# Expert FFN: bias and activation in four ScalarE operations from PSUM, gate on VectorE

**Profile.** One profiled execution on the slowest core, in us unless ns is written; L12 is line 12 of the kernel. 1 busy time (PEld: TensorE's weight loads), 2 busy tenths in 40 slices (PEclk: granted clock), 3 DMA queues, 4 the chain that ended last, 5 costly groups with the idle time before them and its releaser, 6 DMA issues.

```text
span 370.4 us, 7610 instructions
## 1 busy us (share of the span) xinstructions
PE 304.7 (82%) x2031; PEld 244.5 (66%) x2031; DVE 254.8 (69%) x832; ACT 177.6 (48%) x393; POOL 177.1 (48%) x190
## 2 busy tenths in 40 slices
PE   7998777299999999677888999985649999999900
PEld 4775522299999999423556666542339999999900
DVE  4326768577777776166988676888866777777635
ACT  3040502367776776302557671465525666666500
POOL 4223377777765555761100000347777765555520
PEclk9557566589999999879899999999868999999975
DMA  5990011344233201499000000001144333320148
GB/s 157 309 234 2 15 44 45 80 107 119 88 104 94 65 28 36 118 348 270 2 0 3 0 3 0 0 25 44 59 103 110 104 87 100 79 53 22 39 105 236
DMA packets 39353, 31.82 MB, mean 86 GB/s; under 512 B 5528, under 2 KB 33144, under 8 KB 39312
## 3 DMA queue, kind: packets, MB, share of 16 engines
q1 hardware_dynamic: 29052, 20.10, 20.7%
q0 software_dynamic: 4544, 8.54, 6.9%
q10 hardware_dynamic: 5716, 2.69, 2.8%
HBM read 20.52 MB, written 11.70 MB: 87 GB/s over the span
## 4 chain that ended last, share of the span: by engine, by line
PE 61%; DVE 17%; DMA 6%; POOL 5%; issue 5%; ACT 3%; SPq 1%; ACTq 0%; DVEq 0%; POOLq 0%
PE bank L650 20%; PE bank L662 18%; POOL sent L432 4%; DMA back<-contrib 3%; PE bank L690 3%; PE bank L707 3%; PE bank L473 2%; PE bank L640 2%; PE bank L681 2%; ACT nan_junk L952 1%; PE bank L760 1%; DVE sc L1367 1%; PE bank L757 1%; PE bank L485 1%; DMA x_sb<-in_x 1%
## 5 line engine op out<-in xcount | busy, mean ns | idle before, releaser
L420 POOL DMA_INDIRECT contrib<-y_out,xs x78 | 80.8, 1036 | 51.2 <-ACT y_out L929 42.4
L650 PE MATMUL bank<-xT,staged 128*128 128x128 f32 x624 | 86.0, 283 | 2.2 <-DVE staged L1297 2.2
L662 PE MATMUL bank<-w,hid 128*128 x624 | 83.7, 278 | 1.3 <-ACT hid L924 1.3
L650 PEld LDWEIGHTS bank<-xT,staged 128*128 128x128 f32 x624 | 79.3, 199 | 2.6 <-issue 2.6
L662 PEld LDWEIGHTS bank<-w,hid 128*128 128x128 f32 x624 | 76.8, 194 | 1.7 <-issue 1.6
L1307 DVE TENSOR_TENSOR hid<-bank,staged 128x512 f32<-128x512 f32 x78 | 53.9, 692 | 34.8 <-PE bank L650 34.1
L432 POOL DMA_INDIRECT sent<-row,slot x64 | 62.7, 980 | 31.1 <-issue 17.8
L924 ACT ACTIVATE hid<-hid 128x512 f32<-128x512 f32 x78 | 49.2, 630 | 38.9 <-DVE hid L1307 33.7
L473 PE MATMUL bank<-nothing 128*128 128x512 bf16 x139 | 44.5, 464 | 4.6 <-POOL back L439 3.5
L1297 DVE COPY staged<-table 128x646 f32 (+1 forms) x78 | 41.3, 529 | 8.8 <-issue 4.5
L929 ACT ACTIVATE y_out<-y_raw,xs 128x128 f32<-128x128 f32 x78 | 31.3, 401 | 17.1 <-DVE y_raw L1317 11.0
(11 more groups left out here) (232 smaller groups left out, 420.7 us busy)
## 6 DMA issues: line engine op xcount, KB each, us to landing
xs<-sent SPq DMA_DIRECT2D x78, 66.0 KB, 2.0
table<-in_L_ffn_fc_w SPq DMA_DIRECT2D x1, 2048.0 KB, 8.7
back<-contrib SPq DMA_DIRECT2D x8, 256.0 KB, 5.5
back<-contrib ACTq DMA_DIRECT2D x8, 256.0 KB, 6.4
table<-in_L_ffn_we SPq DMA_DIRECT2D x1, 2048.0 KB, 12.7
contrib<-y_out,xs POOLq DMA_INDIRECT x78
sent<-pad_tile SPq DMA_DIRECT2D x18, 66.0 KB
sent<-row,slot POOLq DMA_INDIRECT x64, 2.3
```

Source lines behind the costliest of these rows:

```text
L420: pool.indirect_dma_start(out=contrib[l], out_offset=bass.IndirectOffsetOnAxis(ap=xs[:, j, AT_DEST:AT_DEST + 1].bitcast(I32), axis=0), in_ ...
L650: m = mm(bank[2 + h][:, P * f:P * (f + 1)], staged[:, j % STAGED, P * f:P * (f + 1)], xT[:, h, :], start=True, stop=True)
L662: m = mm(bank[4 + h][:, 0:D], hid[:, h, P * f:P * (f + 1)], w2[:, one(e), f, :].rearrange("p o d -> p (o d)"), start=(f == 0), stop=(f == ...
```

**Old kernel.**

| | before |
|---|---|
| three runs, us | 372.44, 373.35, 370.25 (median 372.44) |
| profiled execution, its own time, us | 372.18 |
| its span, us | 370.4 |
| mean granted TensorE clock | 0.87 |
| FFN of layer 0, first and last `up`, us | 72.2 to 146.3 |
| FFN of layer 1, last `up`, us | 349.7 |

**Computes.**

```python
# layer 0
a = jax.nn.gelu(hdn @ fc1_w[e] + fc1_b[e], approximate=True)     # hdn: layernorm with ln_w[e], ln_b[e]
y = a @ fc2_w[e] + fc2_b[e]
out = out + y * comb[:, e:e + 1]
# layer 1
h = jax.nn.silu(jnp.einsum('nd,edh->enh', xt, we1) + be1[:, None, :])
eo = jnp.einsum('enh,ehd->end', h, we2) + be2[:, None, :]
y = xt + jnp.einsum('ne,end->nd', w, eo)
```

**Modification.** ScalarE waits for `up` and `staged` itself and runs four activations per tile, each on one 128x128 chunk of the PSUM bank with that chunk's bias column, into `hid`. VectorE no longer adds the first bias; after `down` it adds the second bias and then multiplies by the gate. `up` waits for `hid_ready` in place of `hid_biased`. VectorE's order per tile was `add_b1(j)`, `stage(j + 2)`, `add_b2(j - 1)`, and is `stage(j + 2)`, `finish(j)`.

```diff
@@ TensorE, up(j)
                     if j >= 2:
-                        pe.wait_ge(sem("hid_biased"), before + j - 1)
+                        pe.wait_ge(sem("hid_ready"), before + j - 1)
@@ ScalarE, ffn
                 def activate(j):
-                    act.wait_ge(sem("hid_biased"), before + j + 1)
-                    s.activation(hid[:, j % 2, :], hid[:, j % 2, :], func).then_inc(sem("hid_ready"), 1)
-
-                def apply_gate(j):
-
-                    act.wait_ge(sem("y_biased"), before + j + 1)
-                    s.activation(y_out[:, j, :], y_raw[:, j % 2, :], ACT.Copy, scale=xs[:, j, AT_GATE:AT_GATE + 1]).then_inc(sem("y_gated"), 1)
+                    h, q = j % 2, j % STAGED
+                    act.wait_ge(sem("up_done"), before + j + 1)
+                    act.wait_ge(sem("staged"), before + j + 1)
+                    if j >= 2:
+                        act.wait_ge(sem("down_done"), before + j - 1)
+                    for f in range(FC):
+                        m = s.activation(hid[:, h, P * f:P * (f + 1)], bank[2 + h][:, P * f:P * (f + 1)], func,
+                                         bias=staged[:, q, AT_B1 + f:AT_B1 + f + 1])
+                    m.then_inc(sem("hid_ready"), 1)
 
                 copy_xT(0)
-                for j in range(FFN_TILES + 1):
+                for j in range(FFN_TILES):
                     if j + 1 < FFN_TILES:
                         copy_xT(j + 1)
-                    if j < FFN_TILES:
-                        activate(j)
-                    if j >= 1:
-                        apply_gate(j - 1)
+                    activate(j)
@@ VectorE, ffn
-                def add_b1(j):
-
-                    h = j % 2
-                    dve.wait_ge(sem("up_done"), before + j + 1)
-                    dve.wait_ge(sem("staged"), before + j + 1)
-                    if j >= 2:
-                        dve.wait_ge(sem("down_done"), before + j - 1)
-                    v.tensor_tensor(hid[:, h, :].rearrange("p (f q) -> p f q", f=FC), bank[2 + h][:, :].rearrange("p (f q) -> p f q", f=FC),
-                                    staged[:, j % STAGED, AT_B1:AT_B2].unsqueeze(2).broadcast_to([P, FC, P]), ALU.add)\
-                        .then_inc(sem("hid_biased"), 1)
-
-                def add_b2(j):
+                def finish(j):
 
                     h = j % 2
                     dve.wait_ge(sem("down_done"), before + j + 1)
-                    if j >= 2:
-                        dve.wait_ge(sem("y_gated"), before + j - 1)
+                    dve.wait_ge(sem("staged"), before + j + 1)
                     v.tensor_tensor(y_raw[:, h, :], bank[4 + h][:, 0:D], staged[:, j % STAGED, AT_B2:AT_NORM], ALU.add)\
                         .then_inc(sem("y_biased"), 1)
+                    dve.wait_ge(sem("y_biased"), before + j + 1)
+                    v.tensor_scalar(y_out[:, j, :], y_raw[:, h, :], xs[:, j, AT_GATE:AT_GATE + 1], None, ALU.mult).then_inc(sem("y_gated"), 1)
 
                 stage(0)
                 stage(1)
-                for j in range(FFN_TILES + 1):
-                    if j < FFN_TILES:
-                        add_b1(j)
+                for j in range(FFN_TILES):
                     if j + 2 < FFN_TILES:
                         stage(j + 2)
-                    if j >= 1:
-                        add_b2(j - 1)
+                    finish(j)
```

**Effect.** New time over old: 1.038, so slower.

The changed kernel took 388.23 us, median of five runs (384.63 to 393.18), against 370.3 us before (five runs). The ratio is 1.038, 95% interval 1.032 to 1.044: slower by 3.8%. Two of the changed kernel's five runs (392.55 and 393.18 us) were in a slower state of the chip, and the ratios in this document leave such runs out, while the medians keep them. The profiled execution took 388.23 us with a span of 386.4 us, against 372.18 and 370.4 before.

A forecast was written before the change was run, and what follows sets the result against it. The prediction took TensorE's 1.89 us per tile as the pace, with layer 0's loop at 3.95 us against 3.79 costing 0.08 us a tile, 3 us in 39 tiles: likeliest 374 us, range 370 to 379.5.

The forecast's parts named there:

- TensorE sets the pace before, and savings elsewhere save nothing: Both FFN stretches: TensorE runs back to back, 1.89 us per tile; ScalarE and VectorE savings save no time unless waits turn to them.
- Neither ScalarE nor VectorE becomes the limit by sum: FFN, per tile: five starts on ScalarE total 1.75 us and VectorE needs 1.1 us, both under TensorE's 1.89.
- the prediction's bound: ScalarE's new activations: at most 0.35 us from one start to the next, drawn from rows of earlier activations.
- The loop in layer 0 through table copy, ScalarE's copy, activations and `down`: Layer 0, down(j-1) to the end of down(j+1): 3.95 us against two periods of 3.79, costing 0.08 us a tile.
- its 3 us: Layer 0's FFN: the predicted loss over 39 tiles, at 0.08 us a tile; nothing with shorter activations.
- Layer 1 stays at 1.89 us a tile: Second layer's FFN: its copy waits for no table, so the tile period stays at 1.89 us.
- The rival named, PSUM activations that do not overlap, 389 us: ScalarE, both layers: 2.2 and about 2.0 us per tile, costing 16 us in all, 389 us; no separate chance given.

**Why the prediction was wrong.**

A tile of the FFN is two groups of eight matmul instructions on TensorE, `up` and `down`; before them VectorE copies the expert's table two tiles ahead, and ScalarE copies the tile's transposed rows. A length of an FFN is that from its first `up` to its last `down` in one profiled execution.

The prediction said 374 us, a small loss, in the range 370 to 379.5. Measured: 388.23, slower by 3.8%.

**Main cause.** The change lets VectorE copy the expert table for tile j+2 only after it has waited for `down(j-1)` and finished that tile, and layer 0's copy of tile j+2 on ScalarE, and with it `up(j+2)`, waits for that table. So a loop of 4.51 us through VectorE, ScalarE and TensorE sets two tiles, where TensorE alone needs 3.79. Layer 0's FFN went from 76.6 to 89.4 us, which is 12.8 of the 16.0 us of span. With the table copy for tile j+2 put back ahead of the finish of tile j-1 on VectorE, and all else of the change kept, layer 0's FFN took 76.4 us and the kernel 370.0 us, as before the change.

**TensorE sets the pace before, and savings elsewhere save nothing: right.** With the order put back the kernel has VectorE's lighter work and is at 0.997 of the kernel before (0.992 to 1.001), which cannot be told from no difference.

**Neither ScalarE nor VectorE becomes the limit by sum: right.** With the order put back, TensorE was busy in all of the 30 us from 110 to 140, ScalarE in 23.9 and VectorE in 17.3. The new activation took 369 ns and four took 1.13 us, so each starts 0.254 us after the last; the prediction's bound was 0.35. The Trainium skill, "ScalarE: Activation LUTs", section "What ACT_TABLE_LOAD costs", gives 280 ns plus 0.833 ns a column for an activation with a bias pointer, an estimate of 387 ns for 128 columns, and an overlap of about 93 ns between neighbours. The trace has 369 ns and (369 - 254) = 115 ns, so these activations were a little faster than the page's figures, and the measurement decides. With one activation of 128x512 in place of the four, the first bias left out, the kernel took 387.2 us, and layer 0's FFN got 1.1 us shorter.

**The loop in layer 0 through table copy, ScalarE's copy, activations and `down`: right in its links, wrong in its sum.** This is the step that failed. The prediction summed 3.95 us; the trace has 4.51 (from the second bias at 123.86 us to the next at 128.37):

| term | predicted, us | in the trace, us |
|---|---|---|
| second bias | 0.28 | 0.29 |
| multiply | 0.30 | 0.28 |
| from the multiply to the table copy: register read and what follows it | not counted | 0.47 |
| table copy | 0.53 | 0.50 |
| ScalarE's copy, to the first activation | 0.35 | 0.36 |
| four activations | 1.40 | 1.13 |
| `down` | 0.89 | 1.15 |
| hand-overs | 0.20 | 0.33 |
| sum | 3.95 | 4.51 |

The excess over two tiles of TensorE was put at 0.16 us a round and is 0.72. The largest missing term is the register read, which is no row among the busy groups: the expert number is loaded into a register (0.30 us), followed by 0.19 us of register arithmetic and 0.02 of range check in VectorE's sequencer. The load starts with the multiply and is hidden behind it but for its last 0.03 us; the arithmetic, the check, 0.06 us of the sequencer for the copy itself and the short gaps between them make up the rest of the 0.47. Before the change all of this ran while VectorE added the first bias, and the table copy stood right behind that add:

```profile
127.81 0.69 DVE L1307 TENSOR_TENSOR hid<-bank,staged 128x512 f32<-128x512 f32 x1 [0.45 <-PE bank L650]
...
128.56 0.50 DVE L1297 COPY staged<-table 128x646 f32 x1
```

The change took the add away and put a wait for `down` ahead of the read. With the read alone moved ahead of that wait, layer 0's FFN took 79.4 us and the kernel 378.3 us: 10.0 of the 12.8 us came back. Its round took 3.95 us, the very sum of the prediction, and the 2.8 us left are about its 3 us; that they agree is in part luck, as two errors of size cancel. `down` was counted at 0.89 us, the distance of one group from the next on a TensorE that never waits. To its own end it took 1.06 us even there, and 1.15 where it came after a wait, as in this loop. The activations were put 0.27 us too long, which hid that. This row is from the kernel before:

```profile
125.71 1.06 PE L662 MATMUL bank<-w,hid 128*128 x8
```

The Trainium skill, "DMA: Bandwidth & Descriptors", section "Latency and other measured facts", gives a floor of about 600 ns for a `tensor_load`. In this trace the load by itself took 300 to 317 ns from 100 to 140 us, and about 0.52 us with the register work behind it; the measurement decides.

**A leg was missing, at no cost here.** TensorE runs `up(j+2)` ahead of `down(j+1)`, so the table copy holds `down` up by this way too. Both legs end within 0.15 us of each other, which is why fewer activations gave back only 1.1 us.

**Layer 1 stays at 1.89 us a tile: nearly right,** it lost 0.7 us in 39 tiles. The reason given, that its copy waits for no table, was tested: with the changed kernel's order and layer 0's copy made plain as well (the norm's scale and bias left out) layer 0's FFN took 78.5 us and layer 1's 78.4.

**The rival named, PSUM activations that do not overlap, 389 us: wrong,** although its time lies beside the measured one. They overlap (0.254 us from one start to the next, each 0.369 long), and ahead of layer 0's copies ScalarE waited 28.4 us in all for the table copy. A mechanism that gives the right time is not thereby the cause.

**How the parts share it.** The order moved alone, in the kernel before, cost layer 0's FFN 3.9 us (80.5; the kernel 377.9 us). The change with its multiply put back on ScalarE cost 8.3 us (84.9; the kernel 383.2 us), all of it 12.8. These are not terms to be added, as two legs compete and the longer one counts; with the order put back, the whole change cost layer 0's FFN nothing.

**What stays open.** The 2.5 us of the span outside the FFNs. The stretch between the two FFNs alone varied by 6.6 us over the profiled executions, and why it does is not shown.

**What to carry to other kernels.**

Before a prefetch step is moved behind a wait, follow the loop: from the event waited for, through the prefetch and its readers, back to that event, and compare it with the number of tiles that one round serves. Count in it what the engine's sequencer does (a register read for a dynamic address left 0.47 us open here), which the list of busy groups shows only as idle time ahead of an instruction, and which cost nothing where the engine had 0.69 us of other work in hand. When an operation is taken off an engine, ask what it was hiding: here the add of the first bias hid the register read, and a swap of two steps brought back all of the FFN's loss.

**What the runs showed of the hardware.**

Ahead of a table copy at a dynamic address VectorE's sequencer had a register load of 0.30 us, 0.19 us of register arithmetic and 0.02 us of check. Where these came behind a wait and one operation of 0.29 us, 0.47 us lay open between that operation and the copy; behind an add of 0.69 us the copy followed within 0.06 us. A `down` of eight matmul instructions follows its neighbours at 0.89 us in a running stream and takes 1.06 us from its start to its end; after a wait it took 1.15. Four activations of 128x128 from PSUM with a bias took 1.13 us and one of 128x512 from PSUM without a bias 0.59; how much of the difference is the cutting in four and how much the bias, no run here separates.
